# LayerNorm rows and late token tiles in buffers of their own, and an earlier skip term, in a diagonal SSM and MoE kernel on 8 cores

**Profiler page.** The page is one execution under the profiler, slowest core; times in us unless marked ns, Lnnn a source line. Parts: engine busy times, 40 slices in busy tenths (PEclk is TensorE's granted clock), DMA queues, the critical chain, the costliest instruction groups (busy, mean ns, idle before and its releaser), DMA issues.

```text
span 1778.1 us, 37395 instructions; the slowest of 8 cores (1740.0 to 1778.1 us)
## 1 busy us (share of the span) xinstructions
PE 1448.8 (81%) x14464; PEld 999.7 (56%) x14464; DVE 599.5 (34%) x1236; ACT 643.6 (36%) x1572; POOL 741.8 (42%) x830
## 2 busy tenths in 40 slices
PE   0899987521499996899999789689998989999983
PEld 0444444210386774576675567557666667676741
DVE  1675587652101321132232123113222132232334
ACT  2566674311243342233242224223423334242410
POOL 2462144562534452445354235234544435453321
PEclk9999998855699998999999889899999999999997
DMA  9695643289316898799789879979887977861100
GB/s 178 211 205 159 165 131 102 90 152 189 93 21 127 154 178 170 133 177 176 126 143 183 158 127 187 167 130 179 173 133 129 180 140 132 164 119 22 24 1 1
DMA packets 78526, 241.24 MB, mean 136 GB/s; under 512 B 46894, under 2 KB 48910, under 8 KB 67600
## 3 DMA queue, kind: packets, MB, share of 16 engines
q0 software_dynamic: 63664, 190.23, 59.3%
q1 hardware_dynamic: 14688, 48.61, 8.6%
HBM read 1424.49 MB, written 34.53 MB: 821 GB/s over the span
## 4 chain that ended last, share of the span: by engine, by line
PE 53%; DMA 29%; DVE 6%; issue 6%; POOL 3%; ACT 2%; DVEq 0%; SPq 0%; POOLq 0%; ACTq 0%
PE pall L566 22%; PE pall L577 20%; DMA wt<-w1q,widx 18%; PE pall L500 10%; DMA wt<-w2q,widx 6%; DMA xs<-xh 4%; DMA xr<-ssm_x 2%; DVE wt L804 1%; PE pall L552 1%; POOL lst L387 1%; DVE xp L785 1%; PE pall L476 1%; POOL st L310 0%; DVE res L896 0%; POOL out L433 0%
## 5 line engine op out<-in xcount | busy, mean ns | idle before, releaser
L566 PE MATMUL pall<-xT,wt 128*128 128x128 bf16 x9984 | 609.4, 224 | 115.6 <-DMA wt<-w1q,widx 77.9
L566 PEld LDWEIGHTS pall<-xT,wt 128*128 128x128 bf16 x9984 | 591.3, 101 | 140.0 <-issue 130.2
L684 ACT ACTIVATE hA<-pall,b1t 128x128 bf16<-128x128 f32 x624 | 178.9, 371 | 644.5 <-PE pall L566 643.6
L883 DVE TENSOR_TENSOR res<-pall,xg 128x1024 f32<-128x1024 f32 x39 | 47.8, 1225 | 776.6 <-PE pall L577 776.2
L291 POOL DMA_INDIRECT wt<-w2q,widx x152 | 150.6, 991 | 337.9 <-PE pall L577 331.1
L577 PE MATMUL pall<-wt,hB 128*128 128x512 bf16 x1248 | 276.2, 379 | 5.9 <-DMA wt<-w2q,widx 5.9
L577 PE MATMUL pall<-wt,hA 128*128 128x512 bf16 x1248 | 276.8, 379 | 3.3 <-DMA wt<-w2q,widx 1.6
L500 PE MATMUL pall<-xnT,wt 128*128 128x512 bf16 x1024 | 239.4, 392 | 17.7 <-ACT xnT L605 17.7
L291 POOL DMA_INDIRECT wt<-w1q,widx x152 | 153.2, 1008 | 198.0 <-PE pall L566 163.2
L684 ACT ACTIVATE hB<-pall,b1t 128x128 bf16<-128x128 f32 x624 | 177.9, 373 | 141.0 <-PE pall L566 76.7
L577 PEld LDWEIGHTS pall<-wt,hB 128*128 128x128 bf16 x1248 | 121.7, 98 | 154.2 <-issue 8.1
(11 more groups left out here) (128 smaller groups left out, 1057.1 us busy)
## 6 DMA issues: line engine op xcount, KB each, us to landing
xr<-ssm_x SPq DMA_DIRECT2D x32, 512.0 KB, 5.7
wt<-ssm_x SPq DMA_DIRECT2D x16, 512.0 KB, 7.7
wt<-w1q POOLq DMA_DIRECT2D x4, 2048.0 KB
xp<-ssm_x SPq DMA_DIRECT2D x16, 512.0 KB, 4.3
out<-xp SPq DMA_DIRECT2D x16, 512.0 KB, 3.1
wt<-w2q POOLq DMA_DIRECT2D x4, 2048.0 KB
xs<-xh SPq DMA_DIRECT2D x16, 256.0 KB, 5.2
wt<-w1q,widx POOLq DMA_INDIRECT x152
```

The source lines that it names most:

```text
L566: mm = pe.matmul(bank(u % 3)[:, c * 128:(c + 1) * 128], w1sb[q][:, kk * 1024 + f0:kk * 1024 + f0 + 128], xT[b % 2][:, kk * 128:(kk + 1) * ...
L684: a = act.activation(h_of(b, q)[:, (hf * 4 + c) * 128:(hf * 4 + c + 1) * 128], bank(u % 3)[:, c * 128:(c + 1) * 128], AF.Gelu, bias=b1t[b ...
L883: then(tt(r[:], pall[:, b0:b0 + 1024], xg[b % NXG][:], ALU.add), res_sb, b + 1)
```

**Old kernel.**

| | before |
|---|---|
| median of 3 runs | 1774.27 us |
| the profiled execution | 1779.64 us |
| its span, slowest core | 1778.1 us (cores: 1740.0 to 1778.1) |
| PE busy | 1448.8 us (81%) |
| DVE, ACT, POOL busy | 599.5, 643.6, 741.8 us |
| chain that ended last, by engine | PE 53%, DMA 29%, DVE 6%, issue 6%, POOL 3%, ACT 2% |
| of it, DMA xs<-xh | 4% |
| PE busy from 400 to 450 us | 5.22 us |
| one beta add on POOL (L355) | 2.34 us |

**Task.**

```python
x = x + ssm(_layernorm(x))
x = x + moe(_layernorm(x))

def ssm(x):                       # x is the normalised input
    decays = sigmoid(x @ Wd + bd)
    inj = x @ Wi + bi
    h[t] = decays[t] * h[t-1] + inj[t]          # over the 4096 tokens
    return _layernorm(h) * gamma + beta + x

def moe(x):
    gates = softmax over the top 2 of x @ router_w
    for each expert e:
        out = gelu(x @ w1[e] + b1[e]) @ w2[e] + b2[e]       # 1024 -> 4096 -> 1024
        expert_out = _layernorm(x + out) * gamma[e] + beta[e]
        y += gates[:, e] * expert_out
    return y
```

**Modification.**

- The second LayerNorm's rows of tiles 8 to 15 go into `xnT`, the transposed inputs of the projections that are done by then, each tile a piece of its own; the rows of tiles 0 to 7 keep the two buffers `x2`.
- The last four tiles' tokens (z and the sum) are loaded into `xr` instead of `xp`, from slot 54 on, on a semaphore of their own.
- z is made at slot 38 + 2o instead of 40 + 2o, behind the slot's gate activations, and POOL adds beta at slot 39 + 2o instead of 41 + 2o, no longer between the root and the sum; the sum waits for the root by a semaphore of its own.
- The six token buffers `xg` are not cleared any more.
- `xn` and `xnT` are allocated ahead of `xr` and `xp`.

```diff
--- before.py
+++ after.py
@@ -98,10 +98,12 @@
 
     one = ExitStack()
     s1 = lambda n, s, t=F32: one.enter_context(nc.sbuf_tensor(n, s, t))
+
+
+    xn = [s1(f"xn{i}", [128, D], BF16) for i in range(2)]
+    xnT = [s1(f"xnT{i}", [128, 8 * 512], BF16) for i in range(2)]
     xr = [s1(f"xr{i}", [128, D]) for i in range(4)]
     xp = [s1(f"xp{i}", [128, D]) for i in range(4)]
-    xn = [s1(f"xn{i}", [128, D], BF16) for i in range(2)]
-    xnT = [s1(f"xnT{i}", [128, 8 * 512], BF16) for i in range(2)]
     sg = s1("sg", [128, D])
     x2 = [s1(f"xh{i}", [128, D], BF16) for i in range(2)]
     x2T = [s1(f"xhT{i}", [128, D], BF16) for i in range(2)]
@@ -129,6 +131,15 @@
     xo = [w1sb[2].bitcast(F32)[:, i * D:(i + 1) * D] for i in range(4)]
     cmp_, bt = agb_c[:, 0:NB * 8], agb_c[:, 512:512 + 5 * NB]
     one.close()
+
+    def home_z(o):
+
+        return (xp if o < NO - 4 else xr)[o % 4]
+
+    def home_x2(o):
+
+        return x2[o % 2][:] if o < NO // 2 else xnT[o // 4 % 2][:, (o % 4) * D:(o % 4 + 1) * D]
+
     lclr = states[1].bitcast(I32)[:, 0:LROWS // 128 * 16]
 
     two = ExitStack()
@@ -154,8 +165,9 @@
     xr_in = [sem(f"xr_in{i}") for i in range(4)]
     xo_in = [sem(f"xo_in{i}") for i in range(4)]
     xp_in = [sem(f"xp_in{i}") for i in range(4)]
+    xq_in = [sem(f"xq_in{i}") for i in range(4)]
     mid_out = [sem(f"mid_out{i}") for i in range(4)]
-    xs_out = [sem(f"xs_out{i}") for i in range(2)]
+    xs_out = [sem(f"xs_out{i}") for i in range(3)]
     ent_out = [sem(f"ent_out{i}") for i in range(2)]
     w1_in = [sem(f"w1_in{q}") for q in range(4)]
     w2_in = [sem(f"w2_in{q}") for q in range(4)]
@@ -171,7 +183,7 @@
     rtO_sb = sem("rtO_sb")
     rt2_sb = sem("rt2_sb")
     zb_sb = sem("zb_sb")
-    xg_set = sem("xg_set")
+    rtS_sb = sem("rtS_sb")
 
     xnT_ps = sem("xnT_ps")
     gate_ps = sem("gate_ps")
@@ -275,16 +287,21 @@
                 r = (n - 44) // 2
                 if 0 <= r < NO:
                     sp.wait_ge(mid_sb, r + 1)
-                    sp.dma_start(out[r * 128:(r + 1) * 128, :], xp[r % 4][:]).then_inc(mid_out[r % 4], 16)
+                    sp.dma_start(out[r * 128:(r + 1) * 128, :], home_z(r)[:]).then_inc(mid_out[r % 4], 16)
                 o = (n - 36) // 2
-                if 0 <= o < NO:
+                if 0 <= o < NO - 4:
                     if o >= 4:
                         sp.wait_ge(mid_out[o % 4], 16 * (o // 4))
                         sp.wait_ge(x2_sb, o - 3)
                     sp.dma_start(xp[o % 4][:], ssm_x[T_OWN + o * 128:T_OWN + (o + 1) * 128, :]).then_inc(xp_in[o % 4], 16)
+                o = NO - 4 + (n - 54) // 2
+                if n >= 54 and o < NO:
+                    sp.wait_ge(xn_sb, NS)
+                    sp.dma_start(xr[o % 4][:], ssm_x[T_OWN + o * 128:T_OWN + (o + 1) * 128, :]).then_inc(xq_in[o % 4], 16)
                 if 0 <= r < NO:
                     sp.wait_ge(x2_sb, r + 1)
-                    sp.dma_start(xs[r * 128:(r + 1) * 128, :], x2[r % 2][:]).then_inc(xs_out[r % 2], 16)
+                    sp.dma_start(xs[r * 128:(r + 1) * 128, :], home_x2(r)).then_inc(
+                        xs_out[r % 2 if r < NO // 2 else 2], 16)
 
     def pool_engine(gp):
         limit = {v: gp.to_reg(v) for v in (E * CAP - 1, LROWS - 1, T_OWN - 1, E * 128 - 1, E - 1)}
@@ -307,7 +324,7 @@
         def root(st, eps):
 
             then(gp.tensor_scalar(st[:, 14:15], st[:, 13:14], eps, None, ALU.add))
-            then(gp.tensor_tensor(st[:, 14:15], st[:, 14:15], mhalf[:], ALU.pow))
+            return gp.tensor_tensor(st[:, 14:15], st[:, 14:15], mhalf[:], ALU.pow)
 
         def term(st):
 
@@ -316,13 +333,13 @@
 
         def root1(i):
             gp.wait_ge(st1_sb, i + 1)
-            root(st1[i % 2], EPS1)
+            then(root(st1[i % 2], EPS1))
             term(st1[i % 2]).then_inc(rt1_sb, 1)
 
         def rootO(o):
             gp.wait_ge(stO_sb, o + 1)
             st = stO[o % 2]
-            root(st, EPS1)
+            then(root(st, EPS1))
             then(term(st))
             gp.tensor_copy(lnst[:, 4 * o:4 * o + 2], st[:, 14:16])
             gp.tensor_scalar(lnst[:, 4 * o + 2:4 * o + 3], st[:, 14:15], 1.0, None, ALU.add).then_inc(rtO_sb, 1)
@@ -348,16 +365,18 @@
             o = (n - 41) // 2
             if n % 2 == 1 and 0 <= o < NO:
                 gp.wait_ge(stS_sb, o + 1)
-                root(stS[:, (o % 2) * 16:(o % 2 + 1) * 16], EPS1)
+                root(stS[:, (o % 2) * 16:(o % 2 + 1) * 16], EPS1).then_inc(rtS_sb, 1)
+            o = (n - 39) // 2
+            if n % 2 == 1 and 0 <= o < NO:
                 gp.wait_ge(z_sb, o + 1)
                 if o == 0:
                     gp.wait_ge(agb_in, 16)
-                gp.tensor_tensor(xp[o % 4][:], xp[o % 4][:], agb_c[:, D:2 * D], ALU.add).then_inc(zb_sb, 1)
+                gp.tensor_tensor(home_z(o)[:], home_z(o)[:], agb_c[:, D:2 * D], ALU.add).then_inc(zb_sb, 1)
             o = (n - 42) // 2
             if n % 2 == 0 and 0 <= o < NO:
                 gp.wait_ge(st2_sb, o + 1)
                 st = st2[:, (o % 2) * 16:(o % 2 + 1) * 16]
-                root(st, EPS1)
+                then(root(st, EPS1))
                 term(st).then_inc(rt2_sb, 1)
             if n == 64:
                 gp.wait_ge(gate_ps, 16 * NT)
@@ -371,11 +390,6 @@
             if n == 72:
                 gp.wait_ge(sT_ps, NO)
                 gp.dma_start(w2sb[2], w2[2][0:128, :]).then_inc(w2_in[2], 16)
-            if n == 58:
-                gp.wait_ge(xn_sb, NS)
-                for i in range(NXG):
-                    clear = gp.memset(xg[i][:], 0.0)
-                clear.then_inc(xg_set, 1)
             r, part = (n - 55) // 8, (n - 55) % 8
             if n >= 55 and (part < 4 and r < 3 or part == 0 and r == 3):
                 if part == 0:
@@ -402,7 +416,8 @@
             gp.wait_ge(me_in[b % 2], 16 * (b // 2 + 1))
             if b == 0:
                 for i in range(2):
-                    gp.wait_ge(xs_out[i], 16 * NO // 2)
+                    gp.wait_ge(xs_out[i], 16 * NO // 4)
+                gp.wait_ge(xs_out[2], 16 * NO // 2)
             if b >= NXG:
                 gp.wait_ge(res_sb, b - NXG + 1)
             gather(xg[b % NXG][:], xs, me[:, (b % 8) * 16:(b % 8) * 16 + 1], T_OWN - 1).then_inc(xg_in[b % 3], 16)
@@ -435,7 +450,6 @@
                 res[b % 3][:], None, bounds_check=limit[T_OWN - 1], oob_is_err=False, compute_op=ALU.add
             ).then_inc(y_out, 16)
 
-        gp.wait_ge(xg_set, 1)
         fetch_me(0)
         fetch_me(1)
         fetch_x(0)
@@ -525,7 +539,7 @@
                 if o:
                     pe.wait_ge(x2T_sb, o)
                 for kk in range(8):
-                    tp = pe.transpose(bankb(6)[:, kk * 128:(kk + 1) * 128], x2[o % 2][:, kk * 128:(kk + 1) * 128], idb)
+                    tp = pe.transpose(bankb(6)[:, kk * 128:(kk + 1) * 128], home_x2(o)[:, kk * 128:(kk + 1) * 128], idb)
                 tp.then_inc(x2T_ps, 1)
             o = (n - 40) // 2
             if n % 2 == 0 and 0 <= o < NO:
@@ -632,11 +646,13 @@
             o = (n - 43) // 2
             if n % 2 == 1 and 0 <= o < NO:
                 act.wait_ge(rt2_sb, o + 1)
-                if o >= 2:
+                if 2 <= o < NO // 2:
                     act.wait_ge(xs_out[o % 2], 16 * (o // 2))
                     act.wait_ge(x2T_ps, o - 1)
+                if o >= NO // 2:
+                    act.wait_ge(gate_ps, 16 * (OWN0 // 4 + o // 4 + 1))
                 s = st2[:, (o % 2) * 16:(o % 2 + 1) * 16]
-                act.activation(x2[o % 2][:], xp[o % 4][:], AF.Identity, scale=s[:, 14:15],
+                act.activation(home_x2(o), home_z(o)[:], AF.Identity, scale=s[:, 14:15],
                                bias=s[:, 15:16]).then_inc(x2_sb, 1)
             o = (n - 44) // 2
             if n % 2 == 0 and 0 <= o < NO:
@@ -644,12 +660,6 @@
                 if o >= 2:
                     act.wait_ge(lg_ps, o - 1)
                 act.activation(x2T[o % 2][:], bankb(6), AF.Copy).then_inc(x2T_sb, 1)
-            o = (n - 40) // 2
-            if n % 2 == 0 and 0 <= o < NO:
-                act.wait_ge(xp_in[o % 4], 16 * (o // 4 + 1))
-                act.wait_ge(rtO_sb, o + 1)
-                act.activation(xp[o % 4][:], xp[o % 4][:], AF.Identity, scale=lnst[:, 4 * o + 2:4 * o + 3],
-                               bias=lnst[:, 4 * o + 1:4 * o + 2]).then_inc(z_sb, 1)
             if n < N_SLOT:
                 m = n % 8
                 act.wait_ge(gate_ps, 2 * n + 1)
@@ -660,6 +670,15 @@
                 act.activation(dec[n % 4], bank(2 * n % 3), AF.Sigmoid, bias=bdi_c[:, m:m + 1]).then_inc(gate_sb, 1)
                 act.wait_ge(gate_ps, 2 * n + 2)
                 act.activation(inj[n % 4], bank((2 * n + 1) % 3), AF.Identity, bias=bdi_c[:, 8 + m:9 + m]).then_inc(gate_sb, 1)
+            o = (n - 38) // 2
+            if n % 2 == 0 and 0 <= o < NO:
+                if o < NO - 4:
+                    act.wait_ge(xp_in[o % 4], 16 * (o // 4 + 1))
```

(13 more changed lines are left out.)

**Predicted.** The prediction took a chain with two store waits as the bound, then the weight loads; first up-projection near 445 us instead of 468.05 us, so 1774.3 - 24 = 1750 us, 8 times in 10 between 1736 and 1765 us.

**Outcome.** Run time went down by 1.1%.

Over 20 runs of each kernel the ratio of the times is 0.9888, with a 95% interval of 0.9858 to 0.9919: the change makes the kernel 1.1% faster. On the 1774.27 us of before that is 19.9 us (1774.27 x 0.0112). The forecast was 1750 us, a ratio of 0.986. Runs in which one die of the chip ran slower than the other are left out of the ratio; the plain medians, 1775.75 us before and 1775.89 us after, contain them and don't compare.

What follows compares the result with a forecast made beforehand.

Steps and rivals of the forecast that it cites:

- What bounds the stretch: End of the first stage: a chain through sixteen own tiles with row-store waits of 31.89 and 35.81 us, which row buffers remove.
- What takes their place: After the store waits go, five weight loads ahead of the list writes in POOL's queue bound, ending near 440 us less 6 us.
- The slots ahead: Before the weight loads: no clearing of the token buffers (3.63 us in the chain) and fewer beta waits save 6 us together.
- The pace of the last tiles: End of the first stage: sum to sum 10.5 to 11 us instead of 12.8 us, with beta done two slots ahead.
- The sum: Whole kernel: first up-projection about 445 us instead of 468.05 us, 23 us or a little more kept, 1750 us in all.
- the rival, in which stage two takes them back: Loads and stores crowd, list writes land near 460 us, shifted expert loads take the rest: near 1776 us; no own chance given.
- some 10 us to the end of the loads: Between the loads' end and the first up-projection: list gather, token gather and transposes take some 10 us more.

**Why the prediction was right, and where a step of it missed.**

**Main cause.** The kernel became 1.1% faster (ratio 0.9888, 0.9858 to 0.9919; 19.9 us) because stage two starts 21.3 us earlier: its first up-projection moved from 464.7 to 443.4 us, mean of the 8 cores. This is made of two parts. The five weight loads of the first expert are issued 6.6 us earlier, 354.1 us instead of 360.7 us. And from the first of these loads to the first up-projection it takes 89.3 us instead of 104.0 us, which is 14.7 us less, since ScalarE no longer waits for the stores of the second LayerNorm's rows (44.9 us in three waits on the core read before, none after).

**What bounds the stretch: right.** The prediction said that two store waits of 31.89 and 35.81 us lie in the chain and go. They went. With the row buffers alone, nothing else changed, the first up-projection started at 449.7 us, and the time from the first load was 89.6 us, against 89.3 us with the whole change: all but 0.3 us of the 14.7 us.

**What takes their place: right, with one detail differently.** The prediction took the weight loads as the new bound. With three of the five moved behind the list writes, the first up-projection started at 431.6 us instead of 443.4 us, so the loads did hold it back. They had to be paid anyway: the second block then started at 481.4 us instead of 459.5 us (core 5), and the kernel was slower than before (ratio 1.0064, 1.0028 to 1.0099). The detail is where the wait sits. The prediction had the last list writes land behind the loads. In the trace most of the wait comes earlier: the last write of the second of four rounds, issued at 371.04 us behind four loads, was waited for until 417.70 us, because the entry buffers are two and the last round needs the second's again. After the last list writes, at 430.48 us, 3.85 us of wait are left. The Trainium skill, "DMA: Bandwidth & Descriptors", section "Two DMAs through the same engine are not ordered", says that within one queue of one DMA engine descriptors start in order. The trace agrees: with three of the loads moved behind the list writes, the last round found its buffer free at 405.36 us, and the wait behind the last writes was 2.01 us.

**The slots ahead: size right, one cause wrong.** The prediction had 6 us, from the clearing of the token buffers and a few waits for beta. The loads moved 6.6 us. With the clearing alone left out they moved 5.1 us, to 355.5 us. With z and beta back at their old slots and all else as after, they stayed at 353.9 us: the waits for beta gave nothing. Where the other 1.5 us come from no run tells; the row buffers alone moved the loads by 0.6 us.

**The pace of the last tiles: the failed step.** The prediction had 10.5 to 11 us from one sum to the next where it was 12.8 us, by the 2.34 us of the beta add no longer standing between root and sum. On the core read, the sums of the last four tiles started at 360.61, 373.18, 385.30 and 396.13 us: steps of 12.6, 12.1 and 10.8 us, 11.8 us in the mean. With z and beta back at their old slots the three steps took the same 35.52 us together. The rows of the first step show where the 2.34 us went: the beta add now runs beside the sum of the tile before, which took 3.30 us instead of 1.28 us. They also show that most of VectorE's wait ahead of the sum was not the beta add. The moments for the root were ready at 355.23 us, but POOL issued two weight loads and two list writes before it came to the root at 359.55 us, and in the kernel before the same four issues stood there. The last rows were made at 401.18 us, where the prediction had 403 us, but this agreement is luck in part: the first of these sums came 10.3 us earlier than before (360.61 for 370.95 us), not 6 us. Nothing depended on the pace: ScalarE and VectorE then waited until 417.70 us for the list writes, and with z and beta late, where the last rows came at 403.62 us, the first up-projection was at 442.3 us.

**The sum: right.** The first up-projection was forecast at 445 us and started at 444.48 us on the core that was slowest; 23 to 24 us were forecast for the whole and 19.9 us came (8.1 to 14.2 thousandths by the interval, where 13.7 were forecast). The 21.3 us of the stretch are kept to the end within what the interval can tell; the rival, in which stage two takes them back, isn't seen. That the first up-projection came to 0.5 us of the forecast is in part luck. The prediction added some 10 us to the end of the loads. In the trace two paths end almost together: the DMA engines fell idle by 433 us, and the last round, which started at 417.70 us and took 13.8 us for arithmetic and writes, had its entries in the list at 434.33 us. No run parts these two paths.

**What the prediction didn't see: the parts overlap.** With all but the row buffers the first up-projection was at 448.5 us, 16.2 us earlier than before, and with the row buffers alone it was 15.0 us earlier; both together give 21.3 us, not 31.2 us. Beside the rest of the change the row buffers are worth 5.1 us. Leaving out the clearing alone gave 6.9 us (457.8 us), with both store waits still there (31.67 and 36.05 us). So 9.3 us more, to 448.5 us, come from the last four tiles' own token buffers together with early z and beta. That the token buffers are the cause is argued, not shown by a run of its own: with them, no token load stands in SP's queue ahead of the row stores while the weight loads run, and the row waits were 24.0 us instead of 44.9 us. Once the row buffers are there, this makes no difference, as the time from the first load to the first up-projection was 89.6 us without and 89.3 us with the token buffers.

**What to carry to other kernels.**

When waits inside a stretch are removed, look for what must pass through the stretch anyway: here five weight loads that fill the DMA engines set the floor, so that 68 us of store waits in the chain were worth 15 us. Anything that starts such a floor earlier, as leaving out a clearing on the engine that issues the loads, counts in full beside it, while two ways to shorten the wait above it don't add up. Small writes that a later step waits for are best counted with the bulk loads issued ahead of them on the same queue, but moving the bulk behind them pays only if nothing that is needed soon follows on that queue: here the next block's weights did, and were waited for 43.38 us.

**What the runs showed of the hardware.**

A VectorE operation with two inputs in SBUF nearly stood still while a GpSimd add with two inputs in SBUF ran that had started before it. The sum of 128x1024 f32 took 1.28 us alone and 3.30 us beside a GpSimd add of 128x1024 f32, which took 2.33 us either way. The sum overlapped the add by 2.22 us (360.61 to 362.83 us) and took another 1.08 us behind it, so it had done about 0.2 us of its work by then. The kernel before shows the same with the scan of 128x512: 1.28 us alone, 2.75 us beside a beta add, of which 1.08 us came behind the add's end. The pair of add and sum took 3.41 us from the start of the add (360.50 to 363.91 us), against 3.61 us for the two one after the other (2.33 + 1.28): overlapping them gained 0.2 us. The Trainium skill, "GPSIMD Engine Reference", section "Key points", says that GpSimd shares its SBUF interfaces with VectorE and contends with its instructions of two SBUF inputs; the trace agrees with these numbers.

A store of 256 KB on SP's queue, of which the page before gives 5.2 us to landing as the median, was waited for over 31.89 us and 35.81 us in the kernel before, while the weight loads ran on POOL's queue. The queue of its own did not shield it.
